# Softmax denominators of eight heads from sums of their two key tiles: VectorE adds, TensorE multiplies by ones in one run

## Chip, core and metric

One core of a Trainium2 chip runs the whole program in one launch. The metric is the device time in microseconds, the median of three runs. The traced execution is one more run, taken with the hardware profiler.

## What is computed

For each of 8 sequences of 256 positions and 128 channels, three layers follow one another, each with a layer norm in front: half of an attention layer with 16 heads and mixed experts, a delta-rule layer with 4 heads, and half of the same attention layer again. The change is in the attention layer, of which this matters:

```python
q = jnp.einsum('btc,hdc->bhtd', x, Wq)
k = jnp.einsum('btc,hdc->bhtd', x, Wk)
v = jnp.einsum('bthe,bted->bhtd', mix_v, proj_v)
scores = jnp.einsum('bhid,bhjd->bhij', q * scale, k)
probs = jax.nn.softmax(scores, axis=-1)
attn = jnp.einsum('bhij,bhjd->bihd', probs, v)
```

The softmax's denominator of a head and a query is the sum of 256 exponentials, one for each key.

## The kernel before

The five engines run the same order of steps, each its own instructions of it, and meet through semaphores: `full[b]` and `free[b]` for each of the eight PSUM banks, and named ones for tiles in SBUF. A step's bank is fixed in `FFN_BANKS`; `turn` waits until the bank is free, `filled` until it is written, `moved` until it has been read.

An attention pass works on the 8 sequences ("batches") in a pipeline. One turn of it does, interleaved, the attention of one batch (stage "attend"), the output product of the batch before it ("output"), the projections and the shift of the batch behind it ("front"), and the layer norm of the one after that ("norm"). The order in a turn is the list `ATTEND_STEPS`; the last batch of the second pass has `CLOSING_STEPS`, and the last batch of the first pass shares its turn with the delta layer's first steps. There are two passes, so 16 batches are attended: twelve with a front and an output beside them, the first of each pass without an output, the last of each without a front.

The 16 heads are worked in 8 pairs ("scores", c) and 4 groups of four heads ("values", g). Keys lie in two tiles of 128 (`NT` = 2) on the partitions, queries along the free axis.

- ("scores", c): TensorE makes the scores of two heads, L1259 and L1261; ScalarE's `probabilities` takes the exponentials into `PT`, L1050, one 128x512 instruction a head, both key tiles side by side. `PT` has 8 slots, so pair c uses the slots of pair c - 4 again.
- ("values", g): `attended` multiplies `PT` with `v` for the four heads side by side in 32 columns each, L1279 (16 products, which the trace shows as 32 instructions), into bank 6. With a row of ones in place of `v` it makes the denominators, L1286 (8 products, 16 instructions), into bank 7, the tile "den". All four groups add into "den", each into its own row of the 32. ScalarE's `attn_out` copies values out of bank 6, L1058, and after the last group "den", L1055.
- "denT" and "weights": TensorE turns the denominators, L1390; VectorE takes the reciprocals, L951, multiplies them into the output masks, L954, and transposes these to `maskT`, L957, which SP's DMAs spread to `maskP`.
- "blocks": POOL builds `bdo` from `maskP` in four instructions, L699. "aT": VectorE transposes the attended values of the batch before, L969. "omix0", "omix1": TensorE multiplies both, L1352; ScalarE copies to `yT`, L1117. "res": the output product, L1360.
- "xT", "low", "gate", "pv0", "pv1": the next batch's input turned, split in a high and a low part (VectorE L936), its gates and expert values (L1232). ("top", 0) to ("top", 3): VectorE finds the two highest gates of eight in twelve operations, L895 to L909; "mix" and `mixT` follow, L916 and L918, and POOL makes `bdv` of them, L692, which vmix0 to vmix3 use.
- ("qk", c): TensorE projects a pair's queries and keys, L1239 to L1241, ScalarE copies the high part, L1063, VectorE takes the low part, L923, and so empties the bank. ("shift", c): TensorE makes approximate scores, L1248, VectorE the largest of each row, L929.

VectorE's instructions stand in one order with everything else: "aT", then ("top", 0), ("top", 1), ("top", 2), then the low parts of ("qk", 0) and ("qk", 1), and so on.

Of the kernel before, what the change touches and what calls it, by code (L numbers as in the profile page):

```python
# [19 lines left out]
ALU = mybir.AluOpType  # L20
# [3 lines left out]
B, L, C = 8, 256, 128  # L24
P = 128
NT = L // P
# [25 lines left out]


NG, GH = 4, 4
STAGE_OF = {"denT": "attend", "weights": "attend", "blocks": "output", "aT": "output", "res": "output", "mT1": "attend", "v": "attend", "stats": "norm", "normalize": "norm"}
STAGE_OF.update({f"omix{j}": "output" for j in range(2)})
ATTEND_STEPS = [("scores", 0), "v", ("scores", 1), "mT1", "blocks", "xT", ("scores", 2), "low", "aT", ("scores", 3), "gate", "pv0",
                ("values", 0), ("top", 0), "omix0", ("top", 1), ("values", 1), "pv1", "pvT", ("top", 2), ("qk", 0), ("qk", 1),
                ("scores", 4), ("shift", 0), ("top", 3), "omix1", ("scores", 5), ("shift", 1), "mix", ("qk", 2), ("qk", 3),
                ("values", 2), "stats", "res", ("qk", 4), "normalize", ("scores", 6), ("shift", 2), ("qk", 5), ("scores", 7), ("shift", 3),  # L60
                "vmix0", ("qk", 6), "mT0", ("shift", 4), ("values", 3), ("shift", 5), ("qk", 7), "vmix1", ("shift", 6), "vmix2",
                "denT", "weights", ("shift", 7), "vmix3"]
FFN_ORDER = [(STAGE_OF.get(what, "attend" if what[0] in ("scores", "values") else "front"), what) for what in ATTEND_STEPS]
CLOSING_STEPS = [("scores", 0), "v", ("scores", 1), "mT1", "blocks", ("scores", 2), "aT", ("scores", 3), ("values", 0), ("scores", 4),
                 "omix0", ("scores", 5), ("values", 1), ("scores", 6), "omix1", ("scores", 7), ("values", 2), "res", ("values", 3),
                 "denT", "weights"]
CLOSING_ORDER = [(stage, what) for step in CLOSING_STEPS for stage, what in FFN_ORDER if what == step]
FFN_BANKS, side = {}, 0
for stage, what in FFN_ORDER:
    name, c = what if isinstance(what, tuple) else (what, None)  # L70
    if what in ("mT0", "mT1", "xT", "gate", "pv0", "pv1", "res", "denT") or name == "qk" or name[1:4] == "mix":

        FFN_BANKS[what] = [(f"qk{c}" if name == "qk" else what, side)]
        side = 1 - side
    elif name == "shift":
        FFN_BANKS[what] = [(f"S{h}", 2 + h % 2) for h in (2 * c, 2 * c + 1)]
    elif name == "scores":
        FFN_BANKS[what] = [(f"ST{c}{a}", (2 if c in (1, 3) else 4) + a) for a in range(2)]
    elif name == "values":
        FFN_BANKS[what] = [(f"at{c}", 6)] + ([("den", 7)] if c == 0 else [])  # L80


def ffn_jobs(stages, order):
# [124 lines left out]
def build(nc, hid, conv_w, dWq, dWk, dWv, dWb, dWg, norm_w, dWo, fWq, fWk, fWv, fWs, fWd, fWo, out):  # L208
    with ExitStack() as ctx:
        def sb(name, shape, dt=F32):  # L210
            return ctx.enter_context(nc.sbuf_tensor(name, shape, dt))

        def sem(name):
            return ctx.enter_context(nc.semaphore(name))
# [47 lines left out]
        nmT = sb("nmT", [P, 2, L], F32R)  # L262
        sel = sb("sel", [P, NPAIR, P], F32R)
        PT = sb("PT", [P, 8, NT, L])
        attn = sb("attn", [P, 2080])
        den = sb("den", [P, L])
        rden = sb("rden", [P, NT * H])
# [5 lines left out]
        aT = sb("aT", [P, NL, DH])  # L273
# [102 lines left out]
        maskT_ready = sem("maskT_ready")  # L376
        maskP_in = sem("maskP_in")
        den_ready = sem("den_ready")
        bdo_ready = sem("bdo_ready")
        aT_ready = sem("aT_ready")  # L380
        masks_done = sem("masks_done")
# [116 lines left out]
        def filled(eng, jobs, name, i):  # L498
            eng.wait_ge(full[jobs.bank(name)], jobs.done(name, i))
# [209 lines left out]
        def _(dve):  # L709
# [172 lines left out]
            def ffn_turn(phase):  # L882
                def turn_of(jobs, i, norm, front, attend, output, part=None):
# [93 lines left out]
                    for stage, what in jobs.order:  # L977
                        if part is not None and what not in part:
                            continue
                        if stage == "front" and front is not None:  # L980
                            front_step(what)
                        elif stage == "output" and output is not None:
                            output_step(what)
                        elif attend is not None and what == "weights":
                            output_weights()
                        elif norm is not None and what == "stats":
                            layer_stats(norm)
                        elif norm is not None and what == "normalize":
                            normalize(norm, norm + 2 * phase * B, xf)
                        elif attend is not None and what == "v":  # L990
                            dve.transpose(v[:, :, :], vm[:, :, :]).then_inc(v_ready, 1)

# [24 lines left out]
        def _(act):  # L1017
# [18 lines left out]
            def ffn_turn(phase):  # L1036
                def turn_of(jobs, i, norm, front, attend, output, part=None):
# [7 lines left out]
                    def probabilities(c):  # L1045
                        if c >= 4:
                            filled(act, jobs, f"at{c // 2 - 2}", i)
                        slot = 2 * c % 8
                        for a in range(2):
                            act.activation(PT[:, slot + a, :, :], read(f"ST{c}{a}")[:, :].rearrange("p (t i) -> p t i", t=NT),  # L1050
                                           ACT.Exp, scale=DH ** -0.5).then_inc(freeing(f"ST{c}{a}"), 1)
# [127 lines left out]
        def _(pe):  # L1179
# [27 lines left out]
            def ffn_turn(phase):  # L1207
                def turn_of(jobs, i, norm, front, attend, output, part=None):
# [58 lines left out]
                    def attended(g):  # L1267

                        o = out_of(f"at{g}")
                        sums = out_of("den") if g == 0 else bank[jobs.bank("den")]  # L1270
                        for t in range(NT):
                            moved(pe, jobs, f"ST{2 * g + 1}{t}", i)

                        def values():
                            for half in range(2):
                                for tj in range(NT):
                                    for j in range(GH):
                                        h = GH * g + j
                                        last = pe.matmul(o[32 * j:32 * j + 32, L * half:L * half + L], v[:, 32 * half:32 * half + 32, H * tj + h],  # L1279
                                                         PT[:, h % 8, tj, :], start=(tj == 0), stop=(tj == NT - 1))  # L1280
                            done(last, f"at{g}")

                        def denominators():
                            for tj in range(NT):
                                for j in range(GH):
                                    last = pe.matmul(sums[32 * j:32 * j + 32, 0:L], ones[:, g, :], PT[:, (GH * g + j) % 8, tj, :],  # L1286
                                                     start=(g == 0 and tj == 0), stop=(g == NG - 1 and tj == NT - 1), skip_group_check=True)
                            if g == NG - 1:
                                done(last, "den")

                        if g == NG - 1:
                            denominators()
                            values()
                        else:
                            values()
                            denominators()

                    def maxima_turned(half):

# [64 lines left out]
                    for stage, what in jobs.order:  # L1364
                        if part is not None and what not in part:
                            continue
                        name, c = what if isinstance(what, tuple) else (what, None)
                        if stage == "front" and front is not None:
                            front_step(what)
                        elif stage == "output" and output is not None:  # L1370
                            output_step(what)
                        elif stage == "attend" and attend is not None:
                            if what == "mT1":
                                for b in (2, 3):
                                    pe.wait_ge(free[b], jobs.begin(b, i) + CREDIT[b])
                                maxima_turned(1)
                            elif name == "scores":
                                if c == NPAIR // 2:
                                    moved(pe, jobs, "mT1", i)
                                scores(c)  # L1380
                            elif name == "values":
                                if c == 0:
                                    pe.wait_ge(v_ready, attend + (phase * B + 1))
                                attended(c)
                            elif what == "denT":
                                pe.wait_ge(den_ready, attend + (phase * B + 1))
                                pe.sem_inc(free[7], 1)
                                o = out_of("denT")
                                for t in range(NT):
                                    last = pe.transpose(o[:, P * t:P * t + P], den[:, P * t:P * t + P], ident[:, :])  # L1390
                                done(last, "denT")
# [168 lines left out]
```

## Time and profile before

| | us |
|---|---|
| median of three runs | 1034.28 |
| lowest and highest of them | 1033.04, 1037.69 |
| the profiled execution | 1038.52 |
| its span in the trace | 1036.8 |

The first attention pass fills about 30 to 395 us of the span, the delta layer follows until about 640, and the second pass until the end. In rows of a timeline, instructions of one kind that follow one another are merged; "x4" counts them, the time given is that of all, and what stands in brackets is the idle time of the engine just before, with the work that ended it. "PEld" is TensorE's loading of weights.

### The profile page before, as it was taken

The page shows a single profiled execution, that of the slowest core. Times are in us where ns is not written, and L with a number is a line of the kernel's source. Part 1 is how long each engine was busy: PE and PEld are TensorE (multiplying, and loading weights), DVE is VectorE, ACT ScalarE, POOL GpSimd, SP SyncE. Part 2 cuts the span into 40 slices and gives each one's busy share as a digit, 9 for nine tenths or more (in the row PEclk, how much of TensorE's full clock was granted, in tenths as well). Part 3 has the DMA queues.
Part 4 walks back from the last instruction along what each step waited for, and adds up shares of the span by engine and source line. Part 5 has one row for each costly group of instructions (what it writes and reads, how often), then busy time and mean ns, then how long its engine had stood idle before and what let it go on. Part 6 is the DMA issues. An engine that isn't in the chain of part 4 may idle for free.

```text
span 1036.8 us, 37954 instructions
## 1 busy us (share of the span) xinstructions
PE 949.0 (92%) x16714; PEld 748.8 (72%) x16714; DVE 723.2 (70%) x1443; ACT 523.9 (51%) x1104; POOL 212.4 (20%) x243
## 2 busy tenths in 40 slices
PE   5699999999999886999999989789999999999993
PEld 3577878778777665777777777667777787787872
DVE  4778888978787744566656556467878778788723
ACT  3156665666656553333333333145656656666561
POOL 7302121321213213012222100011222212222121
PEclk9599999999999998999999989579999999999995
DMA  5000101101011000000000001001001011010101
GB/s 132 7 17 13 22 9 22 26 9 22 10 21 25 8 2 7 3 3 3 3 3 3 3 3 22 1 2 22 20 16 22 8 22 23 13 23 8 22 8 46
DMA packets 46273, 17.00 MB, mean 16 GB/s; under 512 B 36768, under 2 KB 46112, under 8 KB 46112
## 3 DMA queue, kind: packets, MB, share of 16 engines
q1 hardware_dynamic: 45296, 14.19, 7.0%
q8 instruction: 134, 2.20, 0.9%
q10 hardware_dynamic: 816, 0.39, 0.2%
q14 instruction: 27, 0.22, 0.1%
HBM read 3.04 MB, written 1.05 MB: 4 GB/s over the span
## 4 chain that ended last, share of the span: by engine, by line
PE 80%; DVE 11%; ACT 4%; issue 3%; DMA 1%; POOL 1%; SPq 0%; ACTq 0%; DVEq 0%
PE bank L1279 11%; PE bank L1259 9%; PE bank L1447 9%; PE bank L1329 7%; PE bank L1286 5%; PE bank L1248 4%; PE bank L1239 4%; PE bank L1352 3%; PE bank L1360 3%; PE bank L1232 3%; PE bank L1240 2%; PE bank L1241 2%; PE bank L1261 2%; DVE negm L929 2%; PE bank L1227 2%
## 5 line engine op out<-in xcount | busy, mean ns | idle before, releaser
L929 DVE TENSOR_REDUCE negm<-bank 128x2 f32<-128x512 f32 x256 | 164.4, 684 | 36.1 <-PE bank L1248 32.7
L1050 ACT ACTIVATE PT<-bank 128x512 f32<-128x512 f32 x256 | 137.7, 612 | 52.7 <-PE bank L1261 51.9
L699 POOL TENSOR_TENSOR bdo<-maskP,own 128x512 f32<-128x512 f32 x62 | 87.7, 1446 | 287.9 <-DMA maskP<-maskT 287.9
L923 DVE TENSOR_TENSOR qkl<-bank,qkh 128x512 fp32r<-128x512 f32 x128 | 86.4, 684 | 61.3 <-ACT qkh L1063 61.3
L1279 PE MATMUL bank<-PT,v 128*32 128x256 f32 x2048 | 128.0, 390 | 0.7 <-ACT attn L1058 0.7
L1063 ACT ACTIVATE qkh<-bank 128x512 fp32r<-128x512 f32 x128 | 75.4, 601 | 80.8 <-PE bank L1241 79.0
L1279 PEld LDWEIGHTS bank<-PT,v 128*32 128x32 f32 x2048 | 91.6, 166 | 30.6 <-issue 14.3
L1058 ACT ACTIVATE attn<-bank 128x256 f32<-128x256 f32 x128 | 70.8, 660 | 70.9 <-PE bank L1279 70.9
L692 POOL TENSOR_TENSOR bdv<-mixT,own_pair 128x256 f32<-128x256 f32 x64 | 46.8, 766 | 240.1 <-DVE mixT L918 240.0
L1239 PE MATMUL bank<-xTh,Wh 128*128 128x256 f32 x256 | 90.8, 355 | 3.7 <-DVE qkl L923 3.3
L1329 PE MATMUL bank<-pvT,bdv 32*32 32x64 f32 x4096 | 76.5, 225 | 3.5 <-issue 3.3
L1329 PEld LDWEIGHTS bank<-pvT,bdv 32*32 32x32 f32 x4096 | 65.8, 111 | 13.9 <-issue 8.1
L1240 PE MATMUL bank<-xTl,Wh 128*128 128x256 f32 x256 | 75.1, 293 | 0.0
L1241 PE MATMUL bank<-xTh,Wl 128*128 128x256 f32 x256 | 75.0, 293 | 0.0
L1259 PE MATMUL bank<-qkh 64*128 64x256 f32 x512 | 62.9, 320 | 10.8 <-ACT PT L1050 8.1
L1248 PE MATMUL bank<-qkh 64*128 64x256 f32 x512 | 64.5, 323 | 8.9 <-DVE negm L929 8.8
L1286 PE MATMUL bank<-PT,ones 128*32 128x256 f32 x1024 | 68.7, 384 | 1.7 <-ACT PT L1050 1.7
L1087 ACT ACTIVATE vm<-bank 128x512 f32<-128x512 f32 x64 | 38.2, 597 | 62.2 <-PE bank L1329 62.2
L1117 ACT ACTIVATE yT<-bank 64x256 f32<-64x256 f32 x128 | 51.5, 402 | 32.5 <-PE bank L1352 31.4
L1248 PEld LDWEIGHTS bank<-qkh 64*128 64x128 f32 x512 | 48.6, 198 | 25.8 <-issue 21.1
L1239 PEld LDWEIGHTS bank<-xTh,Wh 128*128 128x128 f32 x256 | 50.8, 199 | 20.2 <-issue 5.4
L1259 PEld LDWEIGHTS bank<-qkh 64*128 64x128 f32 x512 | 41.7, 185 | 29.6 <-issue 16.0
(214 smaller groups left out, 1881.2 us busy)
## 6 DMA issues: line engine op xcount, KB each, us to landing
pvT<-pv SPq DMA_DIRECT2D x256, 32.0 KB
maskP<-maskT SPq DMA_DIRECT2D x64, 32.0 KB, 1.8
x<-L_attn_hidden_states SPq DMA_DIRECT2D x1, 896.0 KB, 8.7
out<-x SPq DMA_DIRECT2D x1, 896.0 KB, 4.8
bdv<-L_ffn_Wq SPq DMA_DIRECT2D x1, 512.0 KB, 5.2
bdv<-L_ffn_Wk SPq DMA_DIRECT2D x1, 512.0 KB, 7.5
bdv<-L_ffn_Wv ACTq DMA_DIRECT2D x1, 256.0 KB, 5.9
bdv<-L_ffn_Wo SPq DMA_DIRECT2D x1, 256.0 KB, 8.0
```

The source lines that it names most:

```text
L699: pool.tensor_tensor(bdo[:, j:j + 8, :, :], maskP[:, :, j:j + 8].rearrange("p e l -> p l e").unsqueeze(2).to_broadcast([P, 8, 8, E]), own4 ...
L929: dve.tensor_reduce(negm[:, :, DH * (h % 2) + h // 2], bank[b][:, :].rearrange("p (n j) -> p n j", n=NT), X, ALU.max, negate=True).then_in ...
L1050: act.activation(PT[:, slot + a, :, :], read(f"ST{c}{a}")[:, :].rearrange("p (t i) -> p t i", t=NT), ACT.Exp, scale=DH ** -0.5).then_inc(f ...
L1239: pe.matmul(oa, Wh[:, h, :], xTh[:, :], start=True, stop=False)
L1240: pe.matmul(oa, Wh[:, h, :], xTl[:, :], start=False, stop=False)
L1241: last = pe.matmul(oa, Wl[:, h, :], xTh[:, :], start=False, stop=True)
L1248: last = [pe.matmul(o[a][:, L * t:L * t + L], qkh[heads(a), c, 0, P * t:P * t + P], qkh[heads(a), c, 1, :], start=True, stop=True) for a i ...
L1259: pe.matmul(o[a][:, L * t:L * t + L], keys[heads(a), c, 1, P * t:P * t + P], queries[heads(a), c, 0, :], start=keys is qkh and queries is ...
L1279: last = pe.matmul(o[32 * j:32 * j + 32, L * half:L * half + L], v[:, 32 * half:32 * half + 32, H * tj + h], PT[:, h % 8, tj, :], start=(t ...
L1286: last = pe.matmul(sums[32 * j:32 * j + 32, 0:L], ones[:, g, :], PT[:, (GH * g + j) % 8, tj, :], start=(g == 0 and tj == 0), stop=(g == NG ...
L1329: last = pe.matmul(o[r, DH * k:DH * k + DH], mix_rows[r, 8 * j + k, :, :].rearrange("p m h -> p (m h)"), pvT[r, 8 * j + k, :], start=True, ...
L1447: last = pe.matmul(o[r, CH * h:CH * h + CH], left, right, start=True, stop=True)
```

## The change

VectorE adds the two key tiles of `PT` for the first eight heads into a new tile `PS`, in two steps of two instructions: "add0" (heads 0 to 3) after "aT" and before ("top", 0), "add1" (heads 4 to 7) before ("top", 1). In the closing order both come after ("values", 0). TensorE no longer makes denominators behind the values of groups 0 and 1; a new step "ones" behind ("values", 1) multiplies ones with `PS`, 8 products for both groups, after a wait for all four sums. It opens bank 7 in place of ("values", 0). Groups 2 and 3 stay as they are. ScalarE waits for a sum before it writes over a slot of `PT`, VectorE for the run of ones of the batch before ahead of its sums.

```diff
--- before.py
+++ after.py
@@ -52,17 +52,17 @@
 
 
 NG, GH = 4, 4
-STAGE_OF = {"denT": "attend", "weights": "attend", "blocks": "output", "aT": "output", "res": "output", "mT1": "attend", "v": "attend", "stats": "norm", "normalize": "norm"}
+STAGE_OF = {"denT": "attend", "weights": "attend", "blocks": "output", "aT": "output", "res": "output", "mT1": "attend", "v": "attend", "add0": "attend", "add1": "attend", "ones": "attend", "stats": "norm", "normalize": "norm"}
 STAGE_OF.update({f"omix{j}": "output" for j in range(2)})
 ATTEND_STEPS = [("scores", 0), "v", ("scores", 1), "mT1", "blocks", "xT", ("scores", 2), "low", "aT", ("scores", 3), "gate", "pv0",
-                ("values", 0), ("top", 0), "omix0", ("top", 1), ("values", 1), "pv1", "pvT", ("top", 2), ("qk", 0), ("qk", 1),
+                ("values", 0), "add0", ("top", 0), "omix0", "add1", ("top", 1), ("values", 1), "ones", "pv1", "pvT", ("top", 2), ("qk", 0), ("qk", 1),
                 ("scores", 4), ("shift", 0), ("top", 3), "omix1", ("scores", 5), ("shift", 1), "mix", ("qk", 2), ("qk", 3),
                 ("values", 2), "stats", "res", ("qk", 4), "normalize", ("scores", 6), ("shift", 2), ("qk", 5), ("scores", 7), ("shift", 3),
                 "vmix0", ("qk", 6), "mT0", ("shift", 4), ("values", 3), ("shift", 5), ("qk", 7), "vmix1", ("shift", 6), "vmix2",
                 "denT", "weights", ("shift", 7), "vmix3"]
 FFN_ORDER = [(STAGE_OF.get(what, "attend" if what[0] in ("scores", "values") else "front"), what) for what in ATTEND_STEPS]
-CLOSING_STEPS = [("scores", 0), "v", ("scores", 1), "mT1", "blocks", ("scores", 2), "aT", ("scores", 3), ("values", 0), ("scores", 4),
-                 "omix0", ("scores", 5), ("values", 1), ("scores", 6), "omix1", ("scores", 7), ("values", 2), "res", ("values", 3),
+CLOSING_STEPS = [("scores", 0), "v", ("scores", 1), "mT1", "blocks", ("scores", 2), "aT", ("scores", 3), ("values", 0), "add0", "add1", ("scores", 4),
+                 "omix0", ("scores", 5), ("values", 1), "ones", ("scores", 6), "omix1", ("scores", 7), ("values", 2), "res", ("values", 3),
                  "denT", "weights"]
 CLOSING_ORDER = [(stage, what) for step in CLOSING_STEPS for stage, what in FFN_ORDER if what == step]
 FFN_BANKS, side = {}, 0
@@ -77,7 +77,9 @@
     elif name == "scores":
         FFN_BANKS[what] = [(f"ST{c}{a}", (2 if c in (1, 3) else 4) + a) for a in range(2)]
     elif name == "values":
-        FFN_BANKS[what] = [(f"at{c}", 6)] + ([("den", 7)] if c == 0 else [])
+        FFN_BANKS[what] = [(f"at{c}", 6)]
+    elif name == "ones":
+        FFN_BANKS[what] = [("den", 7)]
 
 
 def ffn_jobs(stages, order):
@@ -262,6 +264,7 @@
         nmT = sb("nmT", [P, 2, L], F32R)
         sel = sb("sel", [P, NPAIR, P], F32R)
         PT = sb("PT", [P, 8, NT, L])
+        PS = sb("PS", [P, 8, L])
         attn = sb("attn", [P, 2080])
         den = sb("den", [P, L])
         rden = sb("rden", [P, NT * H])
@@ -376,6 +379,8 @@
         maskT_ready = sem("maskT_ready")
         maskP_in = sem("maskP_in")
         den_ready = sem("den_ready")
+        sums_ready = sem("sums_ready")
+        sums_read = sem("sums_read")
         bdo_ready = sem("bdo_ready")
         aT_ready = sem("aT_ready")
         masks_done = sem("masks_done")
@@ -987,6 +992,15 @@
                             layer_stats(norm)
                         elif norm is not None and what == "normalize":
                             normalize(norm, norm + 2 * phase * B, xf)
+                        elif attend is not None and what in ("add0", "add1"):
+                                g, nth = int(what[3]), attend + phase * B
+                                if nth:
+                                    dve.wait_ge(sums_read, nth)
+                                for c in (2 * g, 2 * g + 1):
+                                    for a in range(2):
+                                        moved(dve, jobs, f"ST{c}{a}", i)
+                                    dve.tensor_tensor(PS[:, 2 * c:2 * c + 2, :], PT[:, 2 * c:2 * c + 2, 0, :], PT[:, 2 * c:2 * c + 2, 1, :],
+                                                      ALU.add).then_inc(sums_ready, 1)
                         elif attend is not None and what == "v":
                             dve.transpose(v[:, :, :], vm[:, :, :]).then_inc(v_ready, 1)
 
@@ -1045,6 +1059,7 @@
                     def probabilities(c):
                         if c >= 4:
                             filled(act, jobs, f"at{c // 2 - 2}", i)
+                            act.wait_ge(sums_ready, 4 * (attend + phase * B) + (c - 3))
                         slot = 2 * c % 8
                         for a in range(2):
                             act.activation(PT[:, slot + a, :, :], read(f"ST{c}{a}")[:, :].rearrange("p (t i) -> p t i", t=NT),
@@ -1267,7 +1282,7 @@
                     def attended(g):
 
                         o = out_of(f"at{g}")
-                        sums = out_of("den") if g == 0 else bank[jobs.bank("den")]
+                        sums = bank[jobs.bank("den")]
                         for t in range(NT):
                             moved(pe, jobs, f"ST{2 * g + 1}{t}", i)
 
@@ -1284,16 +1299,28 @@
                             for tj in range(NT):
                                 for j in range(GH):
                                     last = pe.matmul(sums[32 * j:32 * j + 32, 0:L], ones[:, g, :], PT[:, (GH * g + j) % 8, tj, :],
-                                                     start=(g == 0 and tj == 0), stop=(g == NG - 1 and tj == NT - 1), skip_group_check=True)
+                                                     start=False, stop=(g == NG - 1 and tj == NT - 1), skip_group_check=True)
                             if g == NG - 1:
                                 done(last, "den")
 
                         if g == NG - 1:
                             denominators()
                             values()
+                        elif g == 2:
+                            values()
+                            denominators()
                         else:
                             values()
-                            denominators()
+
+                    def first_denominators(n):
+
+                        pe.wait_ge(sums_ready, 4 * n + 4)
+                        o = out_of("den")
+                        for g in range(2):
+                            for j in range(GH):
+                                last = pe.matmul(o[32 * j:32 * j + 32, 0:L], ones[:, g, :], PS[:, GH * g + j, :],
+                                                 start=(g == 0), stop=False, skip_group_check=True)
+                        last.then_inc(sums_read, 1)
 
                     def maxima_turned(half):
 
@@ -1382,6 +1409,8 @@
                                 if c == 0:
                                     pe.wait_ge(v_ready, attend + (phase * B + 1))
                                 attended(c)
+                            elif what == "ones":
+                                first_denominators(attend + phase * B)
                             elif what == "denT":
                                 pe.wait_ge(den_ready, attend + (phase * B + 1))
                                 pe.sem_inc(free[7], 1)
```

## Rows read from the trace of the kernel before

**Rows 1.** The page's first part (busy time of engines) and its chain by engine.

```profile
PE 949.0 (92%) x16714; PEld 748.8 (72%) x16714; DVE 723.2 (70%) x1443; ACT 523.9 (51%) x1104; POOL 212.4 (20%) x243
...
PE 80%; DVE 11%; ACT 4%; issue 3%; DMA 1%; POOL 1%; SPq 0%; ACTq 0%; DVEq 0%
```

**Rows 2.** Windows of 25 us: busy us of PE, PEld, DVE, ACT, POOL (instructions), PE clock, DMA, GB/s.

```profile
425.00:450.00 25.00, 23.18 (x510) 18.51 (x506) 15.30 (x53) 10.02 (x27) 5.37 (x3) 1.00 0.01 3
...
775.00:800.00 25.00, 24.99 (x338) 19.77 (x336) 21.58 (x37) 16.31 (x34) 9.20 (x9) 1.00 0.14 23
```

**Rows 3.** Instructions of L1286 and L896: count, duration ns min/median/max, first and last start.

```profile
L1286 PE MATMUL bank<-PT,ones x1024: 379/379/636, 63.0 to 1008.6; 128*32 128x256 f32 x171
...
L896 DVE TENSOR_TENSOR gdif<-gate,gmax x16: 691/1584/1749, 13.5 to 951.1; 128x512 f32<-128x512 f32 x16
```

**Rows 4.** Timeline, one batch, PE and ACT: start us, us, engine, line, tiles, [idle before].

```profile
778.37 1.99 PE L1279 MATMUL bank<-PT,v 128*32 128x256 f32 x32
...
780.17 1.06 PE L1286 MATMUL bank<-PT,ones 128*32 128x256 f32 x16
780.48 1.10 ACT L1058 ACTIVATE attn<-bank 128x256 f32<-128x256 f32 x2 [1.30 <-PE bank L1279]
781.15 1.15 PE L1352 MATMUL bank<-bdo,aT 128*64 128x64 f32 x32
...
782.23 1.99 PE L1279 MATMUL bank<-PT,v 128*32 128x256 f32 x32
...
784.03 1.06 PE L1286 MATMUL bank<-PT,ones 128*32 128x256 f32 x16
...
785.02 1.13 PE L1232 MATMUL bank<-WvT,xT 128*128 128x512 f32 x2
...
796.05 2.05 PE L1360 MATMUL bank<-WoT,yT 128*128 128x128 f32 x16
```

**Rows 5.** Timeline, the same batch, VectorE and POOL.

```profile
775.07 5.57 POOL L699 TENSOR_TENSOR bdo<-maskP,own 128x512 f32<-128x512 f32 x4 [18.41 <-DMA maskP<-maskT]
...
776.66 2.36 DVE L969 STREAM_TRANSPOSE aT<-attn 128x1024 f32<-128x1024 f32 x2
...
778.95 0.64 DVE L895 TENSOR_REDUCE gmax<-gate 128x64 f32<-128x512 f32 x1
779.63 1.56 DVE L896 TENSOR_TENSOR gdif<-gate,gmax 128x512 f32<-128x512 f32 x1
...
781.22 0.69 DVE L897 SCALAR_TENSOR_TENSOR gsel<-gdif,tie 128x512 f32<-128x512 f32 x1
...
787.58 0.69 DVE L923 TENSOR_TENSOR qkl<-bank,qkh 128x512 fp32r<-128x512 f32 x1 [1.32 <-ACT qkh L1063]
...
788.48 0.69 DVE L923 TENSOR_TENSOR qkl<-bank,qkh 128x512 fp32r<-128x512 f32 x1 [0.21 <-ACT qkh L1063]
...
789.22 1.29 DVE L929 TENSOR_REDUCE negm<-bank 128x2 f32<-128x512 f32 x2
...
794.95 1.25 DVE L923 TENSOR_TENSOR qkl<-bank,qkh 128x512 fp32r<-128x512 f32 x2
```

**Rows 6.** Timeline, VectorE's wait before qk0's low part: first, longest, last of twelve batches.

```profile
111.65 0.69 DVE L923 TENSOR_TENSOR qkl<-bank,qkh 128x512 fp32r<-128x512 f32 x1 [1.05 <-ACT qkh L1063]
...
326.49 0.69 DVE L923 TENSOR_TENSOR qkl<-bank,qkh 128x512 fp32r<-128x512 f32 x1 [1.78 <-ACT qkh L1063]
...
958.40 0.69 DVE L923 TENSOR_TENSOR qkl<-bank,qkh 128x512 fp32r<-128x512 f32 x1 [0.57 <-ACT qkh L1063]
```

**Rows 7.** Timeline, VectorE in a batch where two operations are stretched (one of two).

```profile
188.57 1.61 DVE L896 TENSOR_TENSOR gdif<-gate,gmax 128x512 f32<-128x512 f32 x1
...
190.21 1.76 DVE L897 SCALAR_TENSOR_TENSOR gsel<-gdif,tie 128x512 f32<-128x512 f32 x1
```

**Rows 8.** Timeline, first batch of the second pass: ScalarE's copy and the values after it.

```profile
696.49 1.09 ACT L1058 ACTIVATE attn<-bank 128x256 f32<-128x256 f32 x2 [1.21 <-PE bank L1279]
...
697.64 1.99 PE L1279 MATMUL bank<-PT,v 128*32 128x256 f32 x32 [0.34 <-ACT attn L1058]
```

## Prediction, made before any run of the changed kernel

> **What bounds the kernel now.** I read the page first, then the stretches of 25 us, then one batch of an attention pass instruction by instruction, then the same place in the other batches. TensorE is busy for 92% of the span and holds 80% of the chain that ended last, VectorE 11% [rows 1]. In a stretch inside an attention pass TensorE is busy 24.99 of 25 us at a granted clock of 1.00, but VectorE is busy 21.58 as well [rows 2]. So TensorE is the bound and VectorE runs close behind; an edit that takes work from the first and gives it to the second has to be read where one waits for the other.
>
> Rows 4 show TensorE around the edit: values of group 0 at 778.37, their row of ones at 780.17, omix0 at 781.15, values of group 1 at 782.23, their ones at 784.03, pv1 at 785.02, and the output product "res" at 796.05. Rows 5 show VectorE beside it: aT, then the twelve operations of "top" in a row with no idle time, then the low parts of qk0 and qk1. Only before these two does it wait, 1.32 and 0.21 us, for ScalarE's qkh. From there it runs without a pause to the low part of qk2 (794.95), whose bank "res" takes. That low part ends at 795.64, and res starts at 796.05: VectorE has 0.41 us in hand there, less a semaphore.
>
> Of the 16 batches, 12 have this form (six in each pass, with an output step of the batch before). In all twelve VectorE waits before the low part of qk0: 1.05, 0.60, 0.73, 0.56, 0.95, 1.78, then 1.31, 1.32, 1.26, 1.07, 0.80, 0.57 us, 12.0 in all; the first, the longest and the last stand in [rows 6]. That idle time is what the new work can hide in.
>
> **What TensorE saves.** L1286 has 1024 instructions, 16 for each group of each batch [rows 3]; the change leaves 16 for the first two groups together, so 768. One group's ones take 0.98 us (780.17 to 781.15) [rows 4], so one run in place of two saves 0.98 a batch at most. Not all of it arrives: without ones after group 0, omix0 starts at 780.17 and ends at 781.25, but values of group 1 need bank 6, which ScalarE empties from 780.48 for 1.10 us. TensorE starts 0.06 us after that copy where it waits for it [rows 8], so at 781.64: 0.59 earlier than 782.23. These values then end at 783.44. Moving the wait for bank 7 to the new step costs nothing: it was emptied in the batch before. The clock stays: 23.18 us busy in 25 still had 1.00 [rows 2].
>
> **What VectorE gets.** Four adds, 128x512 f32 with both inputs in SBUF. L896 has this shape and takes 0.69 us undisturbed [rows 3]; two independent operations in a row take 1.25 to 1.29 us, so each costs about 0.60 [rows 5]. Four cost 2.4 us a batch. Their inputs are there: ScalarE makes the exponentials of these heads before the gate copy for which L895 waits anyway. ScalarE's new wait before its later exponentials (789 us and later) is met by then, and VectorE's on the sums of the batch before too.
>
> The place matters. POOL builds bdo from 775.07 to 780.64, and while it does, L896 takes 1.56 us instead of 0.69, ending 0.55 after POOL; L895, with one input, keeps 0.64 [rows 5]. Where aT ends earlier in POOL's run, two operations are stretched, 1.61 and 1.76 us [rows 7]. The first two adds stand ahead of L895, at 779.02, inside this window. I take it that one of them slips in before POOL's last instruction and pushes it back by 0.69, and that the other ends 0.55 after POOL's new end, at 781.88. L895, L896, L897 follow undisturbed (0.68, 0.72, 0.69), so L897 ends at 783.97 instead of 781.91. With 1.20 for the second pair of adds VectorE's delay is 3.26, say X = 3.25 us. In the two batches of [rows 7] the window already stretches two operations; there I take 2.4 + 0.25 = 2.65.
>
> The Trainium skill ("SBUF — State Buffer", Who interferes with whom) says that a VectorE instruction with two SBUF inputs and a GpSimd instruction that reads SBUF block each other for a whole instruction, and that one with a single input does not contend. L895 against L896 agrees; taken at its full length for both adds it gives the third rival's time.
>
> **The sum.** The sums are ready at 781.91 + 3.25 = 785.16; TensorE, ready at 783.44, waits 1.7 us and starts the run of ones at 785.22, then pv1 at 786.21, 1.19 later than before. VectorE reaches the low part of qk0 late by 3.25 - 1.32 = 1.93, that of qk1 by 1.72, and stays so to qk2: it ends at 797.36 and res starts at 797.42, 1.37 late. That is X less the wait before qk0 less 0.56. What hangs on mixT (POOL's bdv, vmix0) and on pv1 (SP's DMAs for pvT) moves by no more than res, which vmix0 follows. After res both engines are late by the same, and the next batch starts from there. For twelve: 10 x 3.25 + 2 x 2.65 - 12.0 - 12 x 0.56 = 19.1 us.
>
> The other four: in the first batch of each pass values of group 1 already wait for ScalarE's copy of group 0 [rows 8] and VectorE idles 2 us at the gate, so nothing changes. In the last batch of each pass VectorE has room; TensorE saves 0.6 to 1 us in each, 0 to 3 in all with what may follow from an earlier projection. I take 1.5. Sum: 19.1 - 1.5 = **+17.6 us**. The profiled execution took 1038.52 us (span 1036.8), so it would take 1056.1; it lay 4.2 us over the median of the runs, 1034.28, from which the forecast counts: **1051.9 us**.
>
> Bounds for X: 2.4 where POOL disturbs no more than now, which gives 12 x 2.4 - 18.7 - 3 = +7 and 1041 us; 4.5 where each of the first adds waits for a whole POOL instruction, 1068 us. I take the value nearest to rows 5, which show that very place.
>
> **The rivals.** *Faster: VectorE hides the adds.* If POOL's window has passed when aT ends, the 0.87 us that L896 loses now comes back, and 0.87 + 1.32 + 0.21 is just the 2.4 of the adds. X would be 1.53, the sums ready at 783.5 when TensorE wants them, and pv1 0.5 earlier: 12 x 0.5 + 1.5 = 7.5, 1026.8 us. It decides where X falls below 1.6. Against it: the window left after aT is 1.62 us here (780.64 less 779.02, [rows 5]), much the same in nine others, and longer in two, and POOL starts on a DMA that follows maskT, which keeps its distance. Chance 0.08. *No change:* the window overlaps half as much and X is about 2.0: 12 x 2.0 - 18.7 - 1.5 = +4, 1038 us. Chance 0.12. *Slower by far:* both first adds wait for a whole instruction of POOL (1.39, a quarter of 5.57): 2 x (0.69 + 1.39) + 1.2 - 0.87 = 4.5, so 54 - 18.7 - 1.5 = +34, 1068 us. For it stands the 1.76 of rows 7; against it that only 1.6 us of POOL's work are left. Chance 0.10. The forecast has 0.70.
>
> **The numbers.** About 0.5%, 5 us, is what a measurement of this kernel can tell from no change. The forecast and the far rival are slower: 0.80; no change 0.12; faster 0.08. The range reaches down to the no-change case and up to just under the far rival: 1037 to 1066 us.
>
> **What would show it.** Right: in a batch of this form TensorE has a gap of 1 to 2 us before the run of ones, released by VectorE's add; no idle time is left on VectorE before the low part of qk0; the period of a batch, 42.7 us now (958.40 less 787.58 over four batches, [rows 5, 6]), is 44 to 44.5; two adds of the four last well over 0.69 us. Wrong: ones following values without a gap; adds short throughout; or res late by more than VectorE, by another wait. If the first batch of a pass became slower, the idle time there was not free.

## The result and the profile after

The changed kernel took 1050.97 us (median of four runs, 1049.35 to 1052.44), the kernel before 1034.59 beside it: a ratio of 1.0154 [1.0137, 1.0171], 1.5% slower. Its profiled execution took 1052.44 us, span 1050.7. The page's first part and its chain, to be read beside [rows 1]:

```profile
PE 936.6 (89%) x16458; PEld 735.1 (70%) x16458; DVE 769.0 (73%) x1507; ACT 522.4 (50%) x1104; POOL 219.0 (21%) x243
...
PE 65%; DVE 19%; ACT 6%; issue 5%; POOL 3%; DMA 0%; SPq 0%; DVEq 0%; ACTq 0%; POOLq 0%
```

TensorE did lose 12.4 us of work, and VectorE got 45.8 more, with 64 more instructions. But TensorE's share of the chain fell from 80 to 65%, and VectorE's rose from 11 to 19%: TensorE now waits. The list of waits says for what (us in total, times, longest):

```profile
PE bank L1321 <- DVE PS L1002: 20.0, 12, 2.2
```

L1321 is the run of ones on the sums, L1002 the add. Twelve times, once in each batch of the common form, TensorE stands before the ones: 1.67 us on average. One such batch in the timeline, the one of [rows 4, 5]:

```profile
784.09 6.10 POOL L704 TENSOR_TENSOR bdo<-maskP,own 128x512 f32<-128x512 f32 x4 [18.81 <-DMA maskP<-maskT]
...
785.67 2.36 DVE L974 STREAM_TRANSPOSE aT<-attn 128x1024 f32<-128x1024 f32 x2
...
786.84 1.99 PE L1294 MATMUL bank<-PT,v 128*32 128x256 f32 x32
...
787.96 2.78 DVE L1002 TENSOR_TENSOR PS<-PT 128x512 f32<-128x512 f32 x2
...
790.14 2.00 PE L1294 MATMUL bank<-PT,v 128*32 128x256 f32 x32 [0.22 <-ACT attn L1073]
790.66 0.67 DVE L900 TENSOR_REDUCE gmax<-gate 128x64 f32<-128x512 f32 x1
791.37 0.69 DVE L901 TENSOR_TENSOR gdif<-gate,gmax 128x512 f32<-128x512 f32 x1
...
792.82 1.29 DVE L1002 TENSOR_TENSOR PS<-PT 128x512 f32<-128x512 f32 x2
794.03 0.68 DVE L904 TENSOR_REDUCE grank<-gsel 128x64 f32<-128x512 f32 x1
...
794.17 1.07 PE L1321 MATMUL bank<-PS,ones 128*32 128x256 f32 x16 [2.03 <-DVE PS L1002]
...
795.17 1.13 PE L1247 MATMUL bank<-WvT,xT 128*128 128x512 f32 x2
...
798.36 1.29 DVE L928 TENSOR_TENSOR qkl<-bank,qkh 128x512 fp32r<-128x512 f32 x2
799.27 1.15 PE L1379 MATMUL bank<-bdo,aT 128*64 128x64 f32 x32
799.57 1.28 DVE L934 TENSOR_REDUCE negm<-bank 128x2 f32<-128x512 f32 x2
...
805.28 1.25 DVE L928 TENSOR_TENSOR qkl<-bank,qkh 128x512 fp32r<-128x512 f32 x2
806.23 2.05 PE L1387 MATMUL bank<-WoT,yT 128*128 128x128 f32 x16
```

Four things are to be seen. The first pair of adds takes 2.78 us and the second 1.29: the first lies in POOL's run of bdo (to 790.19), which itself takes 6.10 us instead of the 5.57 of [rows 5]. L901, the operation that POOL stretched to 1.56 before, is back at 0.69 (in two of the twelve batches at 1.15). The second adds end at 794.11, and the ones start 0.06 after. And the idle time ahead of the low part of qk0 (798.36, [rows 6]) is gone.

How much the twelve batches took can be read from the reciprocals of the denominators, one a batch. The first and the seventh of the second pass, before and then after:

```profile
727.02 0.36 DVE L951 RECIPROCAL rden<-bank 128x32 f32<-128x32 f32 x1 [0.18 <-PE bank L1390]
...
983.26 0.36 DVE L951 RECIPROCAL rden<-bank 128x32 f32<-128x32 f32 x1 [0.18 <-PE bank L1390]
```

```profile
734.39 0.36 DVE L956 RECIPROCAL rden<-bank 128x32 f32<-128x32 f32 x1 [0.18 <-PE bank L1419]
...
998.45 0.36 DVE L956 RECIPROCAL rden<-bank 128x32 f32<-128x32 f32 x1 [0.18 <-PE bank L1419]
```

Six periods took 256.24 us before and 264.06 after, +7.8; in the first pass, read in the same way, 257.54 and 266.13, +8.6. Together +16.4. Below, "period" is this stretch over six, first and second pass: 42.92 and 42.71 before, 44.35 and 44.01 after.

### The profile page after: what moved, and what is told of

Same layout as the page of the kernel before. It is cut to its first block, busy times and chain, and to the rows that moved or that the text cites. A ratio compares the mean times of both kernels' runs of the same rounds, so it can differ in the third digit from the quotient of the medians.

```text
span 1050.7 us, 37599 instructions
## 1 busy us (share of the span) xinstructions
PE 936.6 (89%) x16458; PEld 735.1 (70%) x16458; DVE 769.0 (73%) x1507; ACT 522.4 (50%) x1104; POOL 219.0 (21%) x243
## 4 chain that ended last, share of the span: by engine, by line
PE 65%; DVE 19%; ACT 6%; issue 5%; POOL 3%; DMA 0%; SPq 0%; DVEq 0%; ACTq 0%; POOLq 0%
PE bank L1476 9%; PE bank L1274 7%; PE bank L1294 7%; PE bank L1356 7%; PE bank L1263 4%; DVE PS L1002 4%; PE bank L1254 4%; ACT PT L1065 3%; PE bank L1387 3%; DVE aT L974 3%; PE bank L1301 3%; PE bank L1255 2%; PE bank L1256 2%; DVE negm L934 2%; PE bank L1379 2%
## 5 line engine op out<-in xcount | busy, mean ns | idle before, releaser
L704 POOL TENSOR_TENSOR bdo<-maskP,own 128x512 f32<-128x512 f32 x62 | 94.4, 1555 | 282.1 <-DMA maskP<-maskT 282.1
L1263 PEld LDWEIGHTS bank<-qkh 64*128 64x128 f32 x512 | 47.8, 194 | 28.5 <-issue 25.5
L1274 PEld LDWEIGHTS bank<-qkh 64*128 64x128 f32 x512 | 41.9, 186 | 32.1 <-issue 17.4
L1002 DVE TENSOR_TENSOR PS<-PT 128x512 f32<-128x512 f32 x64 | 62.4, 1016 | 0.5
```

Source lines behind the costliest of these rows:

```text
L704: pool.tensor_tensor(bdo[:, j:j + 8, :, :], maskP[:, :, j:j + 8].rearrange("p e l -> p l e").unsqueeze(2).to_broadcast([P, 8, 8, E]), own4 ...
L1002: dve.tensor_tensor(PS[:, 2 * c:2 * c + 2, :], PT[:, 2 * c:2 * c + 2, 0, :], PT[:, 2 * c:2 * c + 2, 1, :], ALU.add).then_inc(sums_ready, 1)
L1263: last = [pe.matmul(o[a][:, L * t:L * t + L], qkh[heads(a), c, 0, P * t:P * t + P], qkh[heads(a), c, 1, :], start=True, stop=True) for a i ...
L1274: pe.matmul(o[a][:, L * t:L * t + L], keys[heads(a), c, 1, P * t:P * t + P], queries[heads(a), c, 0, :], start=keys is qkh and queries is ...
```

## The experiments

Two theories stood at first. **A:** VectorE is the bound where the change puts work on it, and its adds cost wherever they stand in that stretch; where TensorE waits for them is secondary. **B:** the wait before the ones is the cost, and goes when the ones come later. A third question was how much of the price is POOL's.

**The ones moved behind the wait.** The adds stay; the step "ones" goes to just ahead of the values of group 2, long after the sums.

```diff
-    ("values", 1), "ones", "pv1",
+    ("values", 1), "pv1",
...
-    ("values", 2), "stats", "res",
+    "ones", ("values", 2), "stats", "res",
```

> The changed kernel with the step of ones moved on TensorE from behind the values of group 1 to just ahead of the values of group 2, some 11 us later; all else as changed. Theory A (VectorE's chain): the adds make VectorE late from aT to the low part of qk2, and TensorE only shows it at the first place where they meet. The gap before the ones goes, but the low parts of qk0, qk1 and qk2 keep their place in the batch and TensorE waits for them instead: 1047 to 1052 us, at most 4 us under the changed kernel. Theory B (a badly placed wait): the 1.67 us that TensorE stands before the ones, twelve times 20 us, are the price; moved to where the sums are long ready they go, and about 1031 us remain, under the kernel before.

Measured: 1069.49 us, ratio 1.0328 [1.0299, 1.0358], periods 46.08 and 46.17. B falls. A has the mechanism but not the time. The wait did not go, it moved to omix1:

```profile
PE bank L1379 <- DVE qkl L928: 31.7, 12, 3.0
```

omix1 (L1379) is written to the bank that the low part of qk0 empties. Again twelve times, now 2.64 us on average, since the 0.98 us of the ones no longer fills any of it. Much of the rest of the loss goes with the clock. The granted clock around one such wait (3.03 us, to 112.85), columns as in [rows 2]:

```profile
108.00:111.00 3.00, 1.82 (x22) 1.43 (x21) 2.86 (x5) 1.81 (x4) 0.00 (x0) 1.00 0.20 44
111.00:114.00 3.00, 1.15 (x22) 1.19 (x24) 2.93 (x6) 0.00 (x0) 0.00 (x0) 0.70 0.35 53
114.00:117.00 3.00, 3.00 (x34) 2.74 (x30) 2.47 (x4) 1.65 (x5) 0.00 (x0) 0.50 0.34 47
117.00:120.00 3.00, 3.00 (x24) 2.58 (x24) 2.61 (x6) 1.91 (x4) 0.13 (x1) 0.66 0.24 39
120.00:123.00 3.00, 3.00 (x64) 2.12 (x52) 2.93 (x9) 0.84 (x3) 2.79 (x4) 1.00 0.02 5
```

TensorE had stood for three microseconds and came back to 0.50, the lower of its two levels (1.2 GHz). Nine of the twelve batches have such a fall and periods of 45.9 to 47.8 us; the three without one have 44.5 to 44.9.

**The adds alone.** The kernel before, with the four adds put in and nothing taken out; TensorE doesn't use the sums.

```diff
-    ("values", 0), ("top", 0), "omix0", ("top", 1),
+    ("values", 0), "add0", ("top", 0), "omix0", "add1", ("top", 1),
...
+    dve.tensor_tensor(PS[:, 2 * c:2 * c + 2, :], PT[:, 2 * c:2 * c + 2, 0, :], PT[:, 2 * c:2 * c + 2, 1, :],
+                      ALU.add).then_inc(sums_ready, 1)
```

> The kernel before, with the four adds of VectorE put in at the same places and nobody on TensorE using the sums: TensorE's work and waits are those of before. Theory A: VectorE is late by the adds less its idle time, and the low part of qk2 holds res back by 1.0 to 1.4 us in each of the twelve batches: 1047 to 1052 us, as much as the change itself. Theory B: TensorE waits for no sum, so 1034 to 1038 us.

Measured: 1047.6 us, 1.0133 [1.0117, 1.015], periods 43.93 and 43.96, the time that A gave. The place is another one: TensorE, with the ones of old, waits twelve times at omix1 and not at res, 14.3 us in all; here 0.94:

```profile
790.71 1.29 DVE L925 TENSOR_TENSOR qkl<-bank,qkh 128x512 fp32r<-128x512 f32 x2
...
791.55 1.15 PE L1362 MATMUL bank<-bdo,aT 128*64 128x64 f32 x32 [0.94 <-DVE qkl L925]
```

So nearly the whole loss is VectorE's four adds, without any wait of TensorE for the sums.

**The ones alone.** The changed kernel with PS set once to 1.0 and no adds: the denominators of the first eight heads are left out of the result.

```diff
-    ("values", 0), "add0", ("top", 0), "omix0", "add1", ("top", 1),
+    ("values", 0), ("top", 0), "omix0", ("top", 1),
...
+    dve.memset(PS[:, :, :], 1.0).then_inc(sums_ready, 1)
...
-    pe.wait_ge(sums_ready, 4 * n + 4)
+    pe.wait_ge(sums_ready, 1)
```

> The changed kernel without the adds: PS is filled once at the start and never again, and the run of ones waits for nothing; so the denominators of the first eight heads are left out and a constant stands for them. This is the saving on TensorE alone. Theory A: 0.59 us in each of the twelve batches, since ScalarE's copy of group 0 holds the values of group 1, and 1.5 us in the last ones: 8.6 us under the kernel before, 1026 us. If the whole 0.98 us arrived in all sixteen it would be 1019 us; if VectorE already limits each batch at res, within 4 us of 1034.6.

Measured: 1027.78 us, 0.9938 [0.9921, 0.9955], most periods 42.10, which is 0.60 under the 42.70 of before. That is what TensorE's side of the change is worth if its sums came for nothing, and it is the 0.59 of the prediction. The whole run is 6.6 us under the kernel before (1034.37 beside it), where 8.6 was expected.

**The adds behind POOL's window.** The first experiment, with both pairs of adds behind ("top", 1).

```diff
-    ("values", 0), "add0", ("top", 0), "omix0", "add1", ("top", 1), ("values", 1),
+    ("values", 0), ("top", 0), "omix0", ("top", 1), "add0", "add1", ("values", 1),
```

> The kernel of e1_ones_late with all four adds moved on VectorE from around the first step of top to behind the second, where POOL's bdo instructions are over. Theory A with the port as part of the price: the adds take 0.69 us each instead of up to 1.9, but the second operation of top is stretched again as before; VectorE's delay falls from about 3.0 to 2.4 us, so 12 x 0.6 = 7 us less than e1_ones_late, 1040 to 1045 us, still over the kernel before. Theory C (the port is most of the price): back to 1034 us or less. If the port were no part of it, the same time as e1_ones_late.

Measured: 1060.57 us, 1.0254 [1.0238, 1.027], 9 us under the first experiment beside it. The difference was right; the absolute time missed with that of the experiment on which it was built.

**The ones at omix1.** The changed kernel with the ones just ahead of omix1, where they fill the wait that the first experiment made; then the same with the adds behind ("top", 1).

```diff
-    ("values", 1), "ones", "pv1",
+    ("values", 1), "pv1",
...
-    ("top", 3), "omix1",
+    ("top", 3), "ones", "omix1",
```

> The changed kernel with the run of ones just ahead of omix1, behind the shift of pair 0. In e1 and e2 TensorE waited at omix1, whose bank the low part of qk0 empties; so omix1 is the meeting place with VectorE, and the 0.99 us of ones would stand in that wait and not behind it. Theory A (VectorE's chain from aT to the low part of qk0, 11.1 us in the changed kernel and in e1): omix1 starts no earlier than in the changed kernel by more than 0.2 us, so 1047 to 1051 us, and the idle time stands before omix1. Theory B (the wait before the ones is the price and only its place was wrong in e1 too): 1031 to 1036 us.

> e8 with the four adds moved behind the second step of top, out of POOL's run of bdo; it differs from e8 by that alone. Theory A with the port as part of the price: the first two adds take 0.69 us each instead of 2.7 together, and in return the second operation of top is stretched by up to 0.9 us again; the low part of qk0 comes 0.3 to 0.6 us earlier in each of twelve batches, 1041 to 1045 us against 1047.9 of e8. If the port had no part in the price: the same as e8 within 2 us. If it were most of the price: 1036 us or less.

Measured: 1047.94 us, 1.0127 [1.0103, 1.015] for the first, so B falls here too. TensorE waits at omix1, 18.3 us in twelve times: with a good place for the ones the loss is that of the adds alone (1.0133). The second took 1043.62, 1.0066 [1.0039, 1.0093], period 43.49. Out of POOL's window four adds take 2.50 us, and the operation that stood there before is stretched again:

```profile
782.81 1.65 DVE L901 TENSOR_TENSOR gdif<-gate,gmax 128x512 f32<-128x512 f32 x1
...
787.39 2.50 DVE L1002 TENSOR_TENSOR PS<-PT 128x512 f32<-128x512 f32 x4
...
792.81 1.15 PE L1379 MATMUL bank<-bdo,aT 128*64 128x64 f32 x32 [1.50 <-DVE qkl L928]
```

So the clash with POOL is some 3 to 6 us of the price: each run less the kernel before beside it, the medians differ by 3.3 us, the two ratios by 0.6%. (The 9 us of the experiment before lie between two kernels whose clock falls.) The adds themselves are the rest; the wait at omix1 stays, 1.50 us here.

**The other eight heads.** The kernel before, with adds for heads 8 to 15, which fall later in the batch, and their ones behind ("qk", 7); groups 0 and 1 as before.

```diff
-    ("shift", 3), "vmix0", ("qk", 6), "mT0", ("shift", 4), ("values", 3), ("shift", 5), ("qk", 7), "vmix1",
+    ("shift", 3), "add2", "vmix0", ("qk", 6), "mT0", ("shift", 4), "add3", ("values", 3), ("shift", 5), ("qk", 7), "ones", "vmix1",
```

> The same idea at the other end of the turn: VectorE sums the key tiles of heads 8 to 15, in two steps put where it waits for TensorE in the kernel before (1.3 us before the low part of qk6, 1.4 us before the shift of pair 5), and the run of ones follows qk7. TensorE saves the same 0.98 us a batch. Theory A: the adds hide in that idle time; what is left to hold the gain back is res, which then waits for the low part of qk2, so 0.3 to 0.9 us a batch: 1023 to 1031 us, under the kernel before. If adds on VectorE cost their time wherever they stand: 12 x 1.4 = 17 us over the kernel before.

Measured: 1033.7 us, 0.9988 [0.9976, 0.9999], periods 42.53. The adds do hide, but less came of it than the 1023 to 1031 us expected. With group 2's ones gone, TensorE reaches res sooner and waits there for the low part of qk2, 0.41 us in all twelve batches:

```profile
791.41 1.25 DVE L925 TENSOR_TENSOR qkl<-bank,qkh 128x512 fp32r<-128x512 f32 x2
792.11 2.05 PE L1375 MATMUL bank<-WoT,yT 128*128 128x128 f32 x16 [0.41 <-DVE qkl L925]
```

To fill that wait I moved ("scores", 6) ahead of res, and as a control did the same to the kernel before.

```diff
-    ("values", 2), "stats", "res", ("qk", 4), "normalize", ("scores", 6), ("shift", 2),
+    ("values", 2), ("scores", 6), "stats", "res", ("qk", 4), "normalize", ("shift", 2),
```

> e5 with the scores of pair 6 ahead of res on TensorE, so that res, which lost the row of ones in front of it, does not meet the low part of qk2. Theory A: the whole 0.9 us arrive in twelve batches, about 1022 to 1025 us and 3 to 7 us under e5; if res was no limit in e5, the same as e5 within 2 us.

> Control for e6: the kernel before with the scores of pair 6 moved ahead of res, nothing else. TensorE is busy without a gap either way, so within 3 us of the kernel before.

Measured: 1039.17, 1.0041 [1.0028, 1.0054], and for the control 1047.1, 1.0116 [1.0094, 1.0138]. Both miss. The move alone costs 12 us: TensorE then waits for VectorE's maxima more often (8.8 us in 8 times before), so the pair tells nothing of res.

```profile
PE bank L1248 <- DVE negm L929: 18.4, 20, 2.6
```

A filler that VectorE doesn't meet is the row of ones of group 1, put behind the values of group 2 in the kernel with the last eight summed:

```diff
-    ("values", 2), "stats", "res",
+    ("values", 2), "den1", "stats", "res",
...
+                            if c >= 6:
+                                act.wait_ge(den1_done, attend + (phase * B + 1))
```

> e5 with one more move: the ones of group 1 wait until behind the values of group 2, where the ones of group 2 stood in the kernel before; ScalarE waits for them before it writes over their slots. In e5 TensorE had no idle time taken away before qk0, and met VectorE's low part of qk2 at res. Here pv1, qk0 and all that VectorE waits for come 0.98 us earlier, within the 1.1 us that VectorE idles before the low part of qk0, and 0.9 us of work stand again between the values of group 2 and res. Theory A: the period of a batch falls from 42.5 us in e5 to 41.7 to 41.9, so 1022 to 1027 us, under the kernel before. If the wait at res was not what held e5 back: as e5, 1032 to 1035 us.

Measured: **1027.49 us, 0.9928 [0.991, 0.9946]**, periods 42.09: faster than both kernels, and half a microsecond over the range expected, as the periods of 41.7 to 41.9 weren't reached. Of the 0.98 us of ones saved in a batch 0.61 arrive; where the rest stays was not followed up. The move of den1 alone, in the kernel before, was not run. That it filled the wait at res is read from the trace: the 0.41 us are gone, and the period is 0.44 us shorter. The adds all last 0.68 to 0.69 us, and TensorE no longer waits at res, nor for a sum. The instructions of PS (count, ns min/median/max, first and last start), then the timeline at res:

```profile
L1000 DVE TENSOR_TENSOR PS<-PT x64: 681/684/693, 83.5 to 993.8; 128x512 f32<-128x512 f32 x64
```

```profile
786.95 1.06 PE L1285 MATMUL bank<-PT,ones 128*32 128x256 f32 x16
...
787.94 2.05 PE L1382 MATMUL bank<-WoT,yT 128*128 128x128 f32 x16
```

## Why the prediction came out, point by point

**TensorE's saving** held: 0.59 a batch predicted, 0.60 in the experiment without adds, and values of group 1 start 3.30 us after those of group 0 (predicted 3.27), after a wait of 0.22 for ScalarE's copy.

**The gap before the ones** is there in all twelve batches, 1.67 us on average against 1.7 predicted. The size is in part luck: in the batch that was worked out it is 2.03, in seven others 1.41 to 1.46. Why is told below, with the place.

**VectorE's delay X** was sized a little too large. From the end of aT to the start of the operation behind the second adds the trace after has 6.00 us (788.03 to 794.03); the counterpart before started at 781.95, 2.93 after its aT: 3.07, against 3.25. Over the ten batches that I priced at 3.25 the mean is 3.08; the two priced at 2.65 have 1.8, since both stretches that were there before went away. The picture behind it was right: one of the first adds slips in, the other ends 0.55 after POOL's later end (790.74 against 790.19). Of the two the longer took up to 1.91 us, 1.22 over the undisturbed 0.69, where one instruction of POOL takes 1.39 (a quarter of 5.57); the other took 0.90 to 1.01, and a pair 2.67 to 2.79 where it takes 1.29 undisturbed. The rule of the Trainium skill ("SBUF — State Buffer", Who interferes with whom), a whole instruction of waiting, is thus borne out, nearly, for one add of the two. The rival that charged it to both (4.5) is out.

**The place where the engines meet** was wrong. For the batch of [rows 4, 5] I had pv1 1.19 us late and res 1.37, the difference by VectorE's low part of qk2. Counted from the reciprocal in front of each (the first and the third line below), pv1 is 1.67 late and res 1.70. From pv1 to res TensorE takes 11.06 us (795.17 to 806.23), in [rows 4] 11.03: res adds nothing. The loss arrives at the ones and stays. Where the ones are elsewhere, the next place is omix1, through the low part of qk0 (14.3, 18.3 and 31.7 us in three experiments), not res.

```profile
769.73 0.36 DVE L951 RECIPROCAL rden<-bank 128x32 f32<-128x32 f32 x1 [0.18 <-PE bank L1390]
...
775.79 0.95 DVE L936 TENSOR_TENSOR xTl<-xT,xTh 128x256 fp32r<-128x256 f32 x1 [1.09 <-ACT xTh L1074]
```

```profile
778.21 0.36 DVE L956 RECIPROCAL rden<-bank 128x32 f32<-128x32 f32 x1 [0.18 <-PE bank L1419]
...
784.27 1.47 DVE L941 TENSOR_TENSOR xTl<-xT,xTh 128x256 fp32r<-128x256 f32 x1 [1.09 <-ACT xTh L1089]
```

Two steps failed. One lies ahead of res: I had VectorE 1.93 late at the low part of qk0 and still 1.72 at that of qk2, as the wait of 0.21 between the low parts of qk0 and qk1 falls away. But the two then follow one another in 1.29 us for both. From the first of them to the maxima behind them VectorE took 1.64 us (787.58 to 789.22, [rows 5]) and takes 1.21 (798.36 to 799.57), so it makes up 0.43 and not 0.21, and the rest fits into what it has in hand at res.

The other lies ahead of the ones: by the same count aT ends 0.53 us later than before, for which the prediction had no term. The cause is the operation "low" ahead of aT, with two inputs from SBUF like the adds. It starts 6.06 us after the reciprocal in both traces. But POOL's run of bdo begins 0.72 before it in one (775.07) and 0.18 in the other (784.09), and "low" ends 1.67 and 1.65 after that beginning, so the later POOL begins, the longer "low" takes. (In two batches "low" begins first, and takes 0.43 and 0.42.) I had POOL keep its distance. In the trace after it begins 5.35 to 6.92 us after the reciprocal; the long waits before the ones, 1.81 to 2.19, are the five batches where it begins at 5.66 to 5.99. Why POOL's beginning moves was not followed.

**The clock** was said to stay, and in one batch it didn't. Two gaps of the same length before the ones, to 283.72 and to 794.17, in the trace after:

```profile
283.00:286.00 3.00, 2.28 (x19) 1.18 (x19) 2.90 (x6) 0.00 (x0) 0.00 (x0) 0.79 0.01 3
286.00:289.00 3.00, 3.00 (x15) 2.34 (x16) 2.01 (x4) 1.30 (x3) 0.00 (x0) 0.64 0.03 7
...
793.00:796.00 3.00, 1.83 (x19) 0.90 (x19) 2.93 (x5) 0.25 (x1) 0.00 (x0) 1.00 0.03 5
796.00:799.00 3.00, 3.00 (x29) 2.50 (x29) 2.86 (x6) 1.79 (x3) 0.00 (x0) 1.00 0.07 15
```

The first of these batches has a period of 45.66 us, the other eleven 43.77 to 44.51, on average 44.05 (44 to 44.5 was predicted). From pv1 to res it takes 12.39 us (284.72 to 297.11), the other eleven 11.04 to 11.06: 1.3 of the 16.4 us are the clock's. Without them 15.1 are left, 1.26 a batch. Of the 4.0 us between these and the 19.1 predicted, 3.4 are X by the prediction's own formula (37.8 us in twelve batches, 34.4 measured). The other 0.6 the runs don't divide: res adds less than I had and aT ends later, which pull opposite ways, and two batches of the kernel before are longer than the rest for reasons of their own (43.52 and 43.22 against 42.70). So it is in part luck that the sum came out near: X and the share of res were taken too large, and aT's end and the clock, which had no term in it, gave some of that back.

**The other four batches** missed in part. The last batch of the second pass gained 1.3 us (27.84 to 26.55 us), that of the first lost 0.5 where I had a gain; this wasn't followed further. The start, up to the first denominators, was 2.2 us shorter than in the profiled execution before, but so it was in the other traces too (91.6 to 93.5 us against 93.8), so that is not the change's. With +0.5 for the delta layer and the batch behind it the spans differ by 16.4 - 1.3 + 0.5 - 2.2 + 0.5 = 13.9 us, as they do (1050.7 and 1036.8); the medians of the runs differ by 16.4, against 17.6 forecast.

**The rivals.** That VectorE hides the adds failed on the place, not on the idea: 0.68 us an add and no wait in the last experiment. What was missing here is room ahead of qk0: 1.0 us of idle time a batch, against adds that hold VectorE up by 3.08. No change, which needed X at about 2.0, fell with the same number.

## What to carry to other kernels

Ahead of moving work from a full engine to a nearly full one, find the next place where the first needs a result of the second, and put the new work behind it: four adds cost 13 us between aT and qk0 (1047.6 against 1034.37), and four of the same size behind ("shift", 3) and ("shift", 4) made TensorE wait for none of them. When work is taken from the full engine, it reaches its next such place sooner, and a wait may open there (0.41 us at res). Filling it with work that nobody else queues for (den1 ahead of res) paid 0.6% (1033.7 to 1027.49), filling it with scores cost 0.5% (to 1039.17).

## What the runs showed of the hardware that was not expected

Of two TensorE gaps of 1.98 and 2.03 us before the ones, the shorter was followed by a granted clock of 0.79 and 0.64 in two rows of three microseconds, and cost 1.3 us beyond its length; the other was followed by 1.00, and so was the longest, 2.19 us in the first batch. After a gap of 3.03 us in the first experiment the clock was 0.50 for a whole row. Short waits of TensorE can thus cost more than their length, and don't always; what decides it no run here shows.

A clash with POOL is paid on both sides: the longest add took 1.91 us where 0.68 is undisturbed, and POOL's run of bdo grew from 5.57 to 6.10 us in the batch shown. It falls on whichever two-input operation comes into that window: L901 fell to 0.69 when the adds took its place and rose to 1.65 when they left. Even ahead of both, "low" took 0.95 or 1.47 us by a shift of 0.54 in POOL's beginning, and that shift went on into the ones.
